# A graph-network kernel in which SyncE fetches 32 of every 2,048 gathered rows, one row per DMA

**Profiler page.** How to read it: one execution, slowest core, us unless ns; L and a number is a source line. 1 busy time by engine, 2 the same in 40 slices (tenths; PEclk the granted TensorE clock), 3 DMA queues, 4 the chain that set the end, 5 groups by cost and what they waited for, 6 DMA issues and landing times. The chain is left out here.

```text
span 4274.3 us, 47653 instructions
## 1 busy us (share of the span) xinstructions
PE 3581.6 (84%) x11065; PEld 1634.5 (38%) x11065; DVE 1588.6 (37%) x1883; ACT 927.9 (22%) x1717; POOL 3171.7 (74%) x3348
## 2 busy tenths in 40 slices
PE   7999999999999999998778888888888888888850
PEld 5444444444444444444643333333333333333320
DVE  6444444444444444444522222222222222222224
ACT  3222222222222222222322222222222222222210
POOL 5777777777777777776767777777777777777766
PEclk7555555555555555555855555555555555555555
DMA  4333333333333333333233333333333333333332
GB/s 145 92 91 94 94 90 93 94 90 93 94 91 92 94 94 90 94 94 88 74 78 94 90 93 94 92 92 94 94 90 93 94 91 93 94 91 92 94 81 70
DMA packets 266615, 393.51 MB, mean 92 GB/s; under 512 B 124685, under 2 KB 137412, under 8 KB 266602
## 3 DMA queue, kind: packets, MB, share of 16 engines
q0 software_dynamic: 106432, 163.69, 19.6%
q10 hardware_dynamic: 60226, 159.96, 9.6%
q1 hardware_dynamic: 99944, 69.72, 6.1%
HBM read 223.90 MB, written 169.17 MB: 92 GB/s over the span
## 5 line engine op out<-in xcount | busy, mean ns | idle before, releaser
L362 POOL DMA_INDIRECT rows<-y_table,idx x3126 | 2954.1, 945 | 972.6 <-issue 950.8
L744 DVE TENSOR_TENSOR_SCAN run<-mask_all,run,pair_a 96x512 f32<-96x512 bf16 x780 | 994.7, 1275 | 2488.4 <-PE pair_a L514 2488.4
L514 PE MATMUL pair_a<-ea_sb,w_edge 32*96 32x512 f32 x1564 | 1576.9, 1109 | 0.0
L512 PE MATMUL pair_a<-ident,rows 128*96 128x128 f32 x3126 | 839.6, 424 | 378.3 <-DMA rows<-y_table,idx 370.8
L512 PEld LDWEIGHTS pair_a<-ident,rows 128*96 128x96 f32 x3126 | 500.7, 188 | 1120.8 <-issue 1088.8
L639 ACT ACTIVATE run_rows<-pair_c 128x384 f32<-128x384 f32 (+1 forms) x782 | 383.8, 491 | 2006.6 <-PE pair_c L531 2006.6
L531 PE MATMUL pair_c<-ident,run 96*128 96x96 f32 x3126 | 683.5, 379 | 106.7 <-DVE run L744 106.7
L633 ACT ACTIVATE mask_all<-pair_b 96x512 bf16<-96x512 f32 (+1 forms) x782 | 463.5, 593 | 1076.9 <-PE pair_b L506 1075.9
L531 PEld LDWEIGHTS pair_c<-ident,run 96*128 96x128 f32 x3126 | 484.8, 220 | 511.2 <-issue 303.5
L506 PE MATMUL pair_b<-mask_row,big_row 1*96 1x512 bf16 (+1 forms) x782 | 508.0, 650 | 13.5 <-DMA mask_row<-mask_table 13.5
L514 PEld LDWEIGHTS pair_a<-ea_sb,w_edge 32*96 32x96 f32 x1564 | 305.5, 254 | 279.8 <-issue 279.8
(11 more groups left out here) (79 smaller groups left out, 484.8 us busy)
## 6 DMA issues: line engine op xcount, KB each, us to landing
run_table<-run_rows ACTq DMA_DIRECT2D x392, 384.0 KB, 2.4
rows<-y_table,idx POOLq DMA_INDIRECT x3126, 2.5
ea_sb<-edge_attr_t SPq DMA_DIRECT2D x390, 128.0 KB
idx<-src_tiles SPq DMA_DIRECT2D x392, 4.0 KB, 1.6
mask_row<-mask_table SPq DMA_DIRECT2D x390, 2.0 KB
y_table<-y_sb SPq DMA_DIRECT2D x25, 192.0 KB, 1.9
x_sb<-x_pad SPq DMA_DIRECT2D x12, 384.0 KB, 3.9
y_table<-y_sb ACTq DMA_DIRECT2D x12, 384.0 KB, 2.4
```

The source lines that it names most:

```text
L362: return pool.indirect_dma_start(out=dst, out_offset=None, in_=table, in_offset=bass.IndirectOffsetOnAxis(ap=index, axis=0))
L512: pe.matmul(ps_msg[b][0:D, t * P:(t + 1) * P], rows[s][:, t, :], ident[:], is_transpose=True, start=(t == 0), stop=False)
L514: pe.matmul(ps_msg[b][0:D, 0:w], w_edge[k][s * DE:(s + 1) * DE, :], ea_sb[s * DE:(s + 1) * DE, 0:w], start=False, stop=True).then_inc(m.me ...
L744: dve.tensor_tensor_scan(run[b][:, 0:w], mask_all[b][:, 0:w], ps_msg[b][0:D, 0:w], 0.0 if first else run[1 - b][:, BLOCK - 1:BLOCK], ALU.m ...
```

**Old kernel.**

- median time of the runs: 4273.69 us
- time of the profiled execution (span): 4274.3 us
- TensorE busy: 3581.6 us, 84%
- GpSimd busy: 3171.7 us, 74%
- VectorE busy: 1588.6 us, 37%
- ScalarE busy: 927.9 us, 22%
- granted TensorE clock in the loops: 0.50 of full speed
- mean DMA busy share, rate: about 0.36, 92 GB/s

**Task.**

```python
def _egnn_conv(x, src, dst, edge_attr, W_msg, W_edge, W_root, b):
    msg = x[src] @ W_msg + edge_attr @ W_edge
    agg = jax.ops.segment_max(msg, dst, num_segments=x.shape[0])
    agg = jnp.where(jnp.isneginf(agg), 0.0, agg)
    return agg + x @ W_root + b

h = jnp.maximum(_layernorm(x, axis=-1), 0.0)
c1 = leaky_relu(_egnn_conv(h, src, dst, edge_attr, W1_msg, W1_edge, W1_root, b1))
c2 = leaky_relu(_egnn_conv(c1, src, dst, edge_attr, W2_msg, W2_edge, W2_root, b2))
return x + c2
```

**Change tried.** In every turn of the loop (four blocks, 16 tiles) the last tile's gather takes 96 rows, into a tile of its own (`late`, two of them in turn). The other 32 rows of that tile are fetched by SyncE: it loads the 32 source numbers to one partition, reads 16 of them into registers in each of the two pairs, and issues 16 DMAs of one row of 384 bytes each. SyncE also waits now until the table is stored before its loads of a layer's loop (layer 2) or before its first row (layer 1). The loop body covers two turns, so that the two `late` tiles alternate.

```diff
+LATE = 32
+EARLY = P - LATE
+        late_idx = sb("late_idx", [1, LATE], I32)
+        late = [sb(f"late{q}", [P, D], F32) for q in range(2)]
...
             def load_edges(k):
...
+                    if full and p == 0:
+                        sp.dma_start(late_idx[:], src_run[:, bass.ds(i * (4 * BLOCK) + (4 * BLOCK - LATE), LATE)]
+                                     ).then_inc(m.late_idx_loaded, 16)
                     wait(sp, m.messages, n - 2)
                     sp.dma_start(ea_sb[2 * p * DE:(2 * p + w) * DE, :],
                                  ea_v[bass.ds(n * DE, w * DE), :]).then_inc(m.ea_loaded[p], 16)
...
+                    if full and p == 0:
+                        wait(sp, m.late_idx_loaded, i * 16 + 16)
                     sp.dma_start(mask_row[p][:, 0:w * BLOCK],
                                  mask_load[:, bass.ds(n * BLOCK, w * BLOCK)]).then_inc(m.ea_loaded[p], 16)
+                    if full:
+                        if p == 0:
+                            if k == 0 and isinstance(i, int) and i == 0:
+                                wait_y_stored(sp, 0)
+                        load_late_rows(m, p, q)
...
+            def load_late_rows(m, p, q):
+                half = LATE // 2
+                _, node = nc.values_load_multi_w_load_instructions(
+                    late_idx[0:1, p * half:(p + 1) * half], engines=[mybir.EngineType.SP], min_val=0,
+                    max_val=NBLK * BLOCK - 1,
+                    skip_runtime_bounds_check_because="a source is a node number, below the rows of the table")
+                for j in range(half):
+                    r = EARLY + p * half + j
+                    sp.dma_start(late[q][r:r + 1, :], y_table[bass.ds(node[j], 1), :]).then_inc(m.late_landed[q], 16)
...
+            wait_y_stored(sp, 1)
             over_edges(sp, load_edges(1))
...
                         for t in range(count):
-                            gather(rows[s][:, t, :], y_table, idx[p][:, t + TPB * b:t + TPB * b + 1]
-                                   ).then_inc(m.gathered[s], 16)
+                            c = t + TPB * b
+                            if s == 3 and t == TPB - 1:
+                                gather(late[q][0:EARLY, :], y_table, idx[p][0:EARLY, c:c + 1]).then_inc(m.gathered[s], 16)
+                            else:
+                                gather(rows[s][:, t, :], y_table, idx[p][:, c:c + 1]).then_inc(m.gathered[s], 16)
...
                         wait(pe, m.gathered[s], i * (16 * TPB) + 16 * count)
+                        if s == 3:
+                            wait(pe, m.late_landed[q], v * (16 * LATE) + 16 * LATE)
                         for t in range(count):
-                            pe.matmul(ps_msg[b][0:D, t * P:(t + 1) * P], rows[s][:, t, :], ident[:],
+                            pe.matmul(ps_msg[b][0:D, t * P:(t + 1) * P],
+                                      late[q][:] if s == 3 and t == TPB - 1 else rows[s][:, t, :], ident[:],
                                       is_transpose=True, start=(t == 0), stop=False)
```

More of the change, by code:

```diff
@@ L61, in wait, with build @@
     eng.wait_ge(sem, value)
-def build(nc, x, src_t, dst_t, dst_run, ea_t, weights, out, N, E):
+def build(nc, x, src_t, src_run, dst_t, dst_run, ea_t, weights, out, N, E):
     D = x.shape[1]
@@ L72, in build @@
     LAST_TILES = cdiv(E - (EBLK - 1) * BLOCK, P)
-    assert EBLK == 4 * ITERS + 3 and NBLK % 4 == 1 and D == 96 and DE == 32 and NCOL <= P
+    assert EBLK == 4 * ITERS + 3 and ITERS % 2 == 1 and NBLK % 4 == 1 and D == 96 and DE == 32 and NCOL <= P
     NPAIR = cdiv(EBLK, 2)
@@ L219, in __init__ @@
                 self.gathered = [sem(f"gathered{k}_{s}") for s in range(4)]
+                self.late_idx_loaded = sem(f"late_idx_loaded{k}")
+                self.late_landed = [sem(f"late_landed{k}_{q}") for q in range(2)]
                 self.mask_spread = sem(f"mask_spread{k}")
@@ L264, in over_edges, with quad @@
         def over_edges(eng, step):
-            for p in range(2):
-                step(0, p, [TPB, TPB])
-            with eng.Fori(1, ITERS) as i:
+            def quad(i, q, v):
                 for p in range(2):
-                    step(i, p, [TPB, TPB])
-            step(ITERS, 0, [TPB, TPB])
-            step(ITERS, 1, [LAST_TILES])
+                    step(i, p, [TPB, TPB], q, v)
+            quad(0, 0, 0)
+            quad(1, 1, 0)
+            with eng.Fori(1, ITERS // 2) as v:
+                quad(v * 2, 0, v)
+                quad(v * 2 + 1, 1, v)
+            quad(ITERS - 1, 0, ITERS // 2)
+            step(ITERS, 0, [TPB, TPB], 1, ITERS // 2)
+            step(ITERS, 1, [LAST_TILES], 1, ITERS // 2)
         PAIRS_OF = [cdiv(NPAIR, 2), NPAIR // 2]
@@ L319, in load_edges, with step @@
                 m = edges[k]
-                def step(i, p, tiles):
-                    q, n, w = i * 2 + p, i * 4 + 2 * p, len(tiles)
+                def step(i, p, tiles, q, v):
+                    n, w = i * 4 + 2 * p, len(tiles)
+                    full = not (isinstance(i, int) and i == ITERS)
                     for b in range(2):
                         wait(sp, m.gathered[2 * p + b], i * (16 * TPB))
-                    sp.dma_start(idx[p][:], src_t[bass.ds(q, 1)].rearrange("o p t -> (o p) t")
+                    sp.dma_start(idx[p][:], src_t[bass.ds(i * 2 + p, 1)].rearrange("o p t -> (o p) t")
                                  ).then_inc(m.idx_loaded[p], 16)
+                    if full and p == 0:
+                        sp.dma_start(late_idx[:], src_run[:, bass.ds(i * (4 * BLOCK) + (4 * BLOCK - LATE), LATE)]
+                                     ).then_inc(m.late_idx_loaded, 16)
                     wait(sp, m.messages, n - 2)
@@ L881 @@
         "src_tiles": np.ascontiguousarray(src_pad.reshape(npair, 2 * TPB, P).transpose(0, 2, 1)),
+        "src_run": src_pad.reshape(1, -1),
         "dst_tiles": np.ascontiguousarray(dst_run[1:].reshape(eblk * TPB, P).T),
@@ L893 @@
     out = nc.dram_tensor("out", (N, D), F32, kind="ExternalOutput").ap()
-    build(nc, aps["x_pad"], aps["src_tiles"], aps["dst_tiles"], aps["dst_run"], aps["edge_attr_t"],
+    build(nc, aps["x_pad"], aps["src_tiles"], aps["src_run"], aps["dst_tiles"], aps["dst_run"], aps["edge_attr_t"],
           [[aps[n] for n in layer] for layer in names], out, N, E)
```

**Estimate beforehand.** The prediction took GpSimd's gathers to pace the edge loops, with SyncE's added work barely fitting. It summed 4274 - 31 (shorter gather) + 3 (wait for the stored table) = 4246 us, range 4225 to 4620 us.

**Outcome.** The kernel now needs 5.8% more time.

| | before | after |
|---|---|---|
| median time | 4273.32 us | 4523.69 us |
| lowest to highest | 4272.57 to 4275.29 us | 4515.36 to 4525.27 us |
| profiled execution (span) | 4274.3 us | 4522.2 us |
| ratio to before | | 1.0582 (95% interval 1.0569 to 1.0594) |

The change makes the kernel slower by 250 us, which is 250.4 / 194 = 1.29 us in each of the 194 turns. The page after shows the same work spread over a longer time: every engine's share of the span is lower.

A forecast was written before the change was run, and what follows sets the result against it.

The forecast's parts named there:

- GpSimd set the pace before: Edge loops: GpSimd's gathers, 0.945 us each plus a 0.31 us gap, nearly all issue, make a turn about 20.0 us.
- two thirds of a gather's time go by rows: One gather of 16 loses 32 of 128 rows: 0.16 us saved a turn, 31 us over 194 turns, at most 46 us.
- the wait for the stored table costs some 3 us once: Ahead of layer 2's index load on SyncE: waiting for the stored table adds some 3 us, once.
- a row costs SyncE 0.38 to 0.53 us: SyncE's queue: a one-partition load takes 0.30 us, up to 0.45 us, and its address 0.08 us.
- the queue's turn is 16.8 to 21.6 us and fits, barely,: SyncE's work per edge-loop turn was summed to 16.8 to 21.6 us of the 19.8 us it has, taken to fit.
- the forecast's own terms: SyncE's turn: 32 row loads 12.2 to 17 us, old loads 2.3, index load and addresses about 0.8, register loads 1.5.
- the guessed 1.5: SyncE's queue: 32 register loads a turn were guessed to take 1.5 us.
- the rival: SyncE's turn of 21.6 us paces the edge loops, giving about 4590 us; chance of slower 0.44.
- being late by some us is hidden and only the sum counts: SyncE loads indices one pair ahead, so a delay of some us is hidden; only its queue's total work counts.
- The strongest way to the other side: One-row DMAs queue up at 0.45 us each; SyncE's 21.6 us turn adds 1.6 us a turn, about 4590 us; slower 0.44.

**Why the prediction was wrong.**

Main cause: SyncE's queue became the pace of both edge loops. It needs about 21.3 us for a turn where GpSimd needs 19.97 us, and 194 turns times 1.29 us are the measured 250 us. With half of the single-row DMAs (16 a turn) the kernel took 4276.58 us, as before the change (4274.15 us); with 40 a turn it took 5097.02 us; with all 32 but at addresses fixed in the program, without source numbers and register loads, 4275.78 us. It is the work on the queue that counts and not the number of rows: with 28 rows a turn the kernel took 4596.16 us, longer than with 32, since every second register load then took 3.14 us.

- **That GpSimd set the pace before** was right: 950.8 of the 972.6 us of idle time before its gathers were issue, and 1282 POOL instructions in 1600 us at 16 a turn are the turn of 19.97 us.
- **That two thirds of a gather's time go by rows, saving 0.16 us a turn and 31 us in all,** was wrong. A gather of 96 rows took 0.917 us, one of 128 rows 0.947 us, and the gather right after the short one was 0.012 us longer than the rest. With the split gather alone, its other rows filled in once, the kernel took 4274.41 us against 4274.15 us before (ratio 0.999 to 1.001). So there was nothing to win.
- **That the wait for the stored table costs some 3 us once** had no row behind it and was too high: from the last gather before layer 2 to the first in it 13.4 us passed before the change, 14.7 us with it, and 13.5 to 15.1 us in the kernels that vary it. It carried nothing.
- **That a row costs SyncE 0.38 to 0.53 us** held as a number: they start 0.41 us apart. Its parts did not: the DMA is 0.225 us and not 0.30 us, the two address instructions are 0.066 us, and 0.12 us stand between the instructions, which a sum of durations leaves out.
- **That the queue's turn is 16.8 to 21.6 us and fits, barely,** is the step that failed, and with it the direction. With the measured 0.41 us per row the forecast's own terms give 13.1 + 2.3 + 0.8 + 1.5 = 17.7 us. The turn was 21.3 us because three terms were too small or absent: the register loads took 2.6 us, not the guessed 1.5; the wait for the source numbers, 0.85 us a turn, was in the diff but not in the sum; and some 1.6 us that no other term holds (met waits, address work, the loop's jump) were left out. That the measured time still lies in the range is owed to its upper end, which was taken from the rival. The Trainium skill ("DMA: Bandwidth & Descriptors", section "Latency and other measured facts") puts the floor of a `tensor_load` at about 600 ns. The runs agree, as no register load went below it: 8 numbers took 0.78 us and 16 took 1.24 us. Loading the source numbers a turn ahead took the wait away and brought 123 us back (4400.2 us), about half of the loss.
- **That being late by some us is hidden and only the sum counts** was right: the single-row DMAs cost nothing where the queue had room (4275.78 us with 32 at fixed addresses, 4276.58 us with 16).
- **The strongest way to the other side, that SyncE's turn becomes the pace of the loops,** was the right mechanism, named at about 4590 us by a turn of 21.6 us. Its reason was not: the DMAs did not queue up at 0.45 us; the register loads and the wait filled the turn.

The Trainium skill ("Perfetto Trace Analysis", section "What 'DMA-bound' means") names the sequencer of the issuing engine as one of the things that a DMA-bound kernel can be bound on, and describes its track as solid DMA slices. The trace agrees in part: SyncE's queue had no air left, but its DMA instructions fill only about 9.7 us of the turn of 21.3 us (32 x 0.225 + 2.5), and register loads, addresses, the wait and the gaps between instructions fill the rest. The DMA engines were not the limit: their mean busy share in the loops was 0.32 to 0.33, the same as in the kernel with the split gather alone, which kept the old time; before the change it was 0.36.

**What to carry to other kernels.**

Before work is put on an idle issuing queue, write out its whole turn from the trace: start to start of the DMAs, not their duration, plus register loads, address instructions and every wait for data that it loaded itself a moment before. Leave a margin, since here a queue 1.29 us over the pace of the loop cost 1.29 us in every turn, while the queue that still waited 7.5 us a turn (16 rows) cost nothing; how near a queue may come to the pace was not measured. And measure how much the relieved instruction shortens before moving part of it: here a quarter of the rows was 3% of the gather.

**What the runs showed of the hardware that was not expected.**

- The time of an indirect gather does not follow its rows: 96 rows 0.917 us, 112 rows 0.929 us, 128 rows 0.947 us, but 88 rows 0.977 us and 100 rows 0.992 us (means of the page; 194 gathers each but for 128 rows, with 2932). The groups of the kernels with 28 and with 40 rows on SyncE:

```profile
L395 POOL DMA_INDIRECT late<-y_table,idx x194 | 192.5, 992 | 59.2 <-issue 58.6
```

```profile
L395 POOL DMA_INDIRECT late<-y_table,idx x194 | 189.5, 977 | 59.2 <-issue 59.2
```

- The Trainium skill ("DMA: Bandwidth & Descriptors", section "Why a DMA increments its semaphore by 16 and not by 1") says that a DMA is split over the largest number of engines up to 16 that divides its rows, and names 10 for 100 rows, with an exception on trn2 for some direct copies issued by GpSimd. The order of these times fits that, since 96, 112 and 128 divide by 16 and 88 and 100 do not; that this is the cause is not shown, as no trace here tells how a gather was spread over the engines.
- A register load on SyncE took 0.78 us for 8 numbers, 1.24 us for 16, 1.46 us for 20, and for 14 numbers 1.44 us from the start of the tile and 3.14 us from byte 56. So 14 numbers took longer than 16 even from the start of the tile. The 20 numbers from byte 80 took no longer than those from byte 0, and the 8 from byte 32 no longer either, so a start behind the first byte alone does not explain it. Of the starts tried, 56 is the only one that is not a multiple of 16 bytes; whether that matters was not tried, and the cause stays open.
